# v's first convolution ahead of q's taps, a fourth v tap on VectorE, weight halves regrouped on ScalarE

## The chip, the cores and the metric

The kernel runs on all 8 cores of one Trainium2 chip. Each core takes one image of the batch of 8, and all of them read the same weights. The metric is the device time in microseconds of the slowest core.

## The reference

The input is x with shape (8, 128, 16, 16): 128 channels, 256 pixels an image. Three layers follow each other, each added to its input.

1. A group norm (32 groups), then a convolutional linear attention: a norm over the channels, and for q, k and v each a 1x1 convolution followed by a depthwise 3x3 convolution with 9 taps. q gets a softmax over the 16 channels of a head (8 heads), k a softmax over the pixels. Context = k times v transposed, per head; the output is q times context, silu, and a 1x1 convolution.
2. Attention over the 256 pixels as tokens: 16 window tokens, the others with a local band and one window token each.
3. A mixture of 8 experts (128 to 512 to 128, gelu), of which the top 2 are weighted by a softmax.

```
q = dwconv3x3(conv1x1(fm, wq1), wq_dw)
k = dwconv3x3(conv1x1(fm, wk1), wk_dw)
v = dwconv3x3(conv1x1(fm, wv1), wv_dw)
q = softmax(q, axis=-1) * scale;  k = softmax(k, axis=-2)
ctx = einsum('bnd,bne->bde', k, v);  out = einsum('bnd,bde->bne', q, ctx)
```

## The kernel before

One program is written out by hand for each engine; semaphores order them, and each engine works through its list in order. `P[i]` is the first half (256 columns) of PSUM bank i. The change lies in the first layer, in about the stretch from 11 to 26 us.

TensorE (PE) makes the first 1x1 convolutions of q and k (L460, L461) into P[5] and P[6], then q's depthwise convolution: a tap is a matmul of the shifted image with a diagonal matrix of the tap's weights (`depthwise`, L463), 128 pixels at a time. So there are 3 columns of taps (n) times 2 halves times 3 rows (y), and as each fp32 matmul is two instructions of PE, 12 instructions for each n. Before the first tap PE waits for `q_side_ready`, q's first convolution scaled by the norm on DVE (L988). v's first convolution (L477) stands between q's first and second column. v's taps on PE (L482) are two columns; the third column of v's taps, the pixels to the right, is computed elsewhere: `VALUE_TAPS` = taps 2, 5 and 8. ScalarE (ACT) computes the first of them from the shifted image into P[7] (L791), VectorE (DVE) the second and the third (`value_tap`, L1024), each adding to the one before; the last goes to `v_part`. PE turns ek (k's exponentials, L420), adds `v_part` transposed into v's bank (L487), turns qn (q after its softmax, L420 again), centres X (L494), and forms the context product (L498).

k's depthwise convolution is all on DVE (`key_tap`, L993) but for one tap on ACT (L787). DVE scales v's first convolution (L1012) between k's tap 4 and tap 5. Then comes q's softmax, in order: maximum (L1019), k's maximum (L1021), difference (L1023), v's tap 1, sum (L1032), reciprocal (L1034), v's tap 2, the product qn (L1037). ACT makes the exponentials of q and k in between (L794, L796).

The experts' weights are split in two halves for the third layer, 16 pieces: the high half of a piece is made on ACT (`high_weights`, L753), the low half on POOL behind it (`low_weights`, L906). ACT places the high halves between its other work: `high_weights(3, 6)` behind v's first tap, `(6, 8)` behind ek, `(8, 9)` behind the copy of v and the load of silu's table, `(9, 10)` behind silu. After that comes the norm of the second layer (`rsqrt(1, ...)`, L811), whose logarithm is L749. POOL waits for `aqs` (L1074), a tile of the second layer, before it goes on to the last pieces.

At the start and once more at L446 PE multiplies zeros (`keep_clock`, the dummies); the change leaves them.

Of the kernel before, what the change touches and what calls it, by code (L numbers as in the profile page):

```python
# [9 lines left out]
ALU = mybir.AluOpType  # L10
# [29 lines left out]
TAPS = 9  # L40
# [51 lines left out]
def hybrid_kernel(nc, x_d, const_d, rows_d, taps_d, conv_d, attn_d, bv_d, gate_b_d, expert_d, comb_d, out_d):  # L92
    with ExitStack() as ctx:
# [202 lines left out]

        VALUE_TAPS = (2, 5, 8)

# [116 lines left out]
        def _(pe):  # L415
# [44 lines left out]
            mm(P[5], tile(first_w, 0), xc[:, :], start=True, stop=True).then_inc(q_first, 1)  # L460
            mm(P[6], tile(first_w, 1), xc[:, :], start=True, stop=True).then_inc(k_first, 1)  # L461

            def depthwise(m, out, sides, n):  # L463

                x = SIDES[n]
                for half in range(2):
                    for y in range(3):
                        t = mm(tile(out, half), neighbours(sides[x], x, y, half), tile(diag[m], 3 * n + y),  # L468
                               start=(n == 0 and half == 0 and y == 0), stop=(m == 0 and n == 2 and y == 2), skip_group_check=True)
                return t  # L470

            for n in range(3):
                pe.wait_ge(diag_made, n + 1)
                pe.wait_ge(q_side_ready, n + 1)
                t = depthwise(0, P[0], q_side, n)
                if n == 0:
                    mm(P[7], tile(first_w, 2), xc[:, :], start=True, stop=True).then_inc(v_first, 1)  # L477
            t.then_inc(qT_ready, 1)
# [259 lines left out]
        def _(act):  # L738
# [52 lines left out]
            S(P[7], value_image(0), ACT.Copy, scale=value_weight(0)).then_inc(vt_part, 1)  # L791
            high_weights(3, 6)
            act.wait_ge(qd_ready, 1)
            S(P[0], P[0], ACT.Exp).then_inc(eq_ready, 1)  # L794
            act.wait_ge(kmax_ready, 1)
            S(ek[:, :], k[:, :], ACT.Exp, bias=negkmax[:, :], accum_out=ksum[:, :]).then_inc(ek_ready, 1)  # L796
            high_weights(6, 8)
            act.wait_ge(ekT_ready, 1)
# [3 lines left out]
            nc.scalar.preload_act_table_set("silu_and_others")  # L802
            high_weights(8, 9)

# [3 lines left out]
            S(parbias[:, :], const("parscale"), ACT.Copy, scale=col("bq")).then_inc(parbias_ready, 1)  # L808
            high_weights(9, 10)

# [147 lines left out]
        def _(dve):  # L958
# [49 lines left out]
            dve.wait_ge(taps_in, 16)  # L1008
            for t in (0, 2, 3, 4):
                key_tap(t)  # L1010
            dve.wait_ge(v_first, 1)
            V.tensor_tensor(side_image(v_side[1]), pixels(P[7]), pixels(rstd[:, :]), ALU.mult).then_inc(v_side_ready, 1)  # L1012
            for t in range(5, TAPS):
                key_tap(t)
            dve.wait_ge(kt_odd, TAPS // 2)
            dve.wait_ge(kt_even, TAPS // 2 + 1)
            V.tensor_tensor(k[:, :], P[1], k_acc[:, :], ALU.add).then_inc(k_ready, 1)
            dve.wait_ge(qT_ready, 1)
            V.tensor_reduce(qmax[:, :], heads(P[0]), AX.X, ALU.max).then_inc(qmax_ready, 1)  # L1019
# [3 lines left out]
            V.tensor_tensor(heads(P[0]), heads(P[0]), per_head(qmax), ALU.subtract).then_inc(qd_ready, 1)  # L1023
            def value_tap(i):  # L1024

                dve.wait_ge(vt_part, i)
                V.scalar_tensor_tensor(v_part[:, :] if i == len(VALUE_TAPS) - 1 else P[7], value_image(i), value_weight(i), P[7],
                                       ALU.mult, ALU.add).then_inc(vt_part, 1)

            value_tap(1)  # L1030
            dve.wait_ge(eq_ready, 1)
            V.tensor_reduce(qsum[:, :], heads(P[0]), AX.X, ALU.add).then_inc(q_norm, 1)  # L1032
            dve.wait_ge(q_norm, 1)
            V.reciprocal(qrec[:, :], qsum[:, :]).then_inc(q_norm, 1)  # L1034
            value_tap(2)
            dve.wait_ge(q_norm, 2)
# [230 lines left out]
```

## Time and profile before

| what | value |
|---|---|
| median of 3 runs | 71.62 us (71.47 to 71.94) |
| profiled execution, own time | 71.57 us |
| span of its slowest core (core 5) | 69.9 us |
| spans of its cores | 67.4 to 69.9 us |
| busy: PE, PE weight loads | 62.9 us (90%), 56.2 us (80%) |
| busy: DVE, ACT, POOL | 43.5 us (62%), 44.8 us (64%), 39.2 us (56%) |

Times in the rows are microseconds from the span's start on core 5. Busy time is from the first to the last cycle of an instruction; PE's matmuls overlap each other, and their ends are modelled. The chain that ended last goes back from the last instruction to whatever released each step; its pieces of PE end where the next step could go on, so they are set a little later than PE's own starts.

### The profile page before, as it was taken

The numbers are of one execution on the slowest core, as the hardware profiler recorded it, in microseconds if no ns is written. First come the engines' busy times: TensorE is split into PE (matmuls) and PEld (weight loads), VectorE is DVE, ScalarE is ACT, GpSimd is POOL, SyncE is SP. The second block draws the span as 40 slices with busy tenths as digits, with TensorE's granted clock in tenths as the row PEclk, the third lists the DMA queues.
The fourth block names the chain that finished last, engine by engine and source line by source line (L and its number), as shares of the span: only waits on it lengthen the run. The fifth ranks groups of instructions, "written<-read, shape, count | busy, mean of one in ns | idle before, by whom it ended". The sixth has DMA issues, their size and how long they took to land.

```text
span 69.9 us, 1750 instructions; the slowest of 8 cores (67.4 to 69.9 us)
## 1 busy us (share of the span) xinstructions
PE 62.9 (90%) x630; PEld 56.2 (80%) x630; DVE 43.5 (62%) x123; ACT 44.8 (64%) x108; POOL 39.2 (56%) x60
## 2 busy tenths in 40 slices
PE   5979899999999799998997959999999999999910
PEld 5959595999998556776996739999999999999900
DVE  2034234968964274857658037897598589999850
ACT  2402359929699876444869587988795968767000
POOL 3904999999999945199940770037600045649100
PEclk9999999999999999999999999999999999999999
DMA  0797999999970000000000000000002960000002
GB/s 0 221 165 185 330 293 292 303 330 337 332 285 14 0 0 0 5 14 0 0 0 9 0 0 0 0 0 9 0 5 67 315 222 11 0 0 0 0 0 75
DMA packets 2780, 6.67 MB, mean 96 GB/s; under 512 B 450, under 2 KB 979, under 8 KB 2772
## 3 DMA queue, kind: packets, MB, share of 16 engines
q1 hardware_dynamic: 2480, 6.42, 29.6%
q10 hardware_dynamic: 292, 0.15, 0.7%
q8 instruction: 5, 0.08, 0.5%
q14 instruction: 3, 0.02, 0.1%
HBM read 6.43 MB, written 0.14 MB: 94 GB/s over the span
## 4 chain that ended last, share of the span: by engine, by line
PE 77%; DVE 6%; ACT 6%; DMA 5%; issue 2%; DVEq 0%; ACTq 0%
PE bank L635 17%; PE bank L666 15%; PE bank L468 11%; DMA X<-in_x 5%; PE bank L581 1%; PE bank L420 1%; PE bank L460 1%; PE bank L690 1%; PE bank L461 1%; PE bank L450 1%; PE bank L454 1%; PE bank L629 1%; PE bank L622 1%; PE bank L522 1%; PE bank L519 1%
## 5 line engine op out<-in xcount | busy, mean ns | idle before, releaser
L910 POOL TENSOR_TENSOR w_split_lo<-expert,w_split_hi 128x512 fp32r<-128x512 f32 x13 | 16.2, 1268 | 4.2 <-ACT w_split_hi L758 4.2
L870 ACT ACTIVATE hid<-bank,expert 128x256 f32<-128x256 f32 x32 | 13.5, 474 | 4.0 <-PE bank L635 3.2
L1163 DVE TENSOR_TENSOR hid_split_lo<-hid,hid_split_hi 128x512 fp32r<-128x512 f32 (+1 forms) x17 | 11.5, 693 | 0.2
L954 POOL TENSOR_TENSOR X<-X,prod_y 128x256 f32<-128x256 f32 x6 | 5.4, 904 | 9.0 <-DVE prod_y L1170 8.6
L635 PE MATMUL bank<-hs_split_hi,w_split_hi 128*128 128x256 f32 x32 | 9.2, 290 | 0.8 <-DVE hs_split_hi L1138 0.8
L635 PE MATMUL bank<-hs_split_hi,w_split_lo 128*128 128x256 f32 x32 | 9.0, 283 | 0.0
L635 PE MATMUL bank<-hs_split_lo,w_split_hi 128*128 128x256 f32 x32 | 8.8, 285 | 0.0
L666 PE MATMUL bank<-hid_split_lo,w_split_hi 128*128 128x256 f32 x28 | 8.1, 291 | 0.0
L666 PE MATMUL bank<-hid_split_hi,w_split_hi 128*128 128x256 f32 x28 | 8.1, 289 | 0.0
L666 PE MATMUL bank<-hid_split_hi,w_split_lo 128*128 128x256 f32 x28 | 7.9, 283 | 0.0
L758 ACT ACTIVATE w_split_hi<-expert 128x512 fp32r<-128x512 f32 x13 | 7.7, 619 | 0.0
L635 PEld LDWEIGHTS bank<-hs_split_hi,w_split_hi 128*128 128x128 f32 x32 | 6.0, 189 | 1.1 <-POOL w_split_lo L910 1.1
L635 PEld LDWEIGHTS bank<-hs_split_hi,w_split_lo 128*128 128x128 f32 x32 | 6.0, 189 | 0.0
L635 PEld LDWEIGHTS bank<-hs_split_lo,w_split_hi 128*128 128x128 f32 x32 | 5.9, 189 | 0.0
L872 ACT ACTIVATE hid_split_hi<-bank,expert 128x256 fp32r<-128x256 f32 x12 | 5.8, 484 | 0.0
L468 PEld LDWEIGHTS bank<-diag,q_side 128*128 128x128 f32 x36 | 5.2, 228 | 0.7 <-POOL diag L901 0.7
L666 PEld LDWEIGHTS bank<-hid_split_hi,w_split_hi 128*128 128x128 f32 x28 | 5.3, 188 | 0.2 <-issue 0.2
L666 PEld LDWEIGHTS bank<-hid_split_lo,w_split_hi 128*128 128x128 f32 x28 | 5.3, 188 | 0.2
L1154 DVE CAST hid_split_hi<-hid 128x512 fp32r<-128x512 f32 (+1 forms) x11 | 4.4, 398 | 1.6 <-ACT hid L870 1.6
L468 PE MATMUL bank<-diag,q_side 128*128 128x128 f32 x36 | 5.4, 313 | 0.0
L666 PEld LDWEIGHTS bank<-hid_split_hi,w_split_lo 128*128 128x128 f32 x28 | 5.3, 189 | 0.0
L434 PE MATMUL bank<-const-float32-0.0 128*128 128x256 f32 x17 | 4.3, 437 | 0.8 <-PEq L1260 0.8
(262 smaller groups left out, 145.3 us busy)
## 6 DMA issues: line engine op xcount, KB each, us to landing
expert<-in_expert SPq DMA_DIRECT2D x8, 514.5 KB, 11.9
share<-comb_rows SPq DMA_DIRECT2D x4, 256.0 KB, 3.6
con<-in_const SPq DMA_DIRECT2D x1, 342.0 KB, 9.6
attn_w<-in_attn SPq DMA_DIRECT2D x1, 324.0 KB, 8.7
conv_w<-in_conv SPq DMA_DIRECT2D x1, 199.0 KB, 3.3
taps_w<-in_taps ACTq DMA_DIRECT2D x1, 137.0 KB, 3.4
X<-in_x SPq DMA_DIRECT2D x1, 128.0 KB, 3.2
out<-X SPq DMA_DIRECT2D x1, 128.0 KB, 1.7
```

The costliest lines, as they stand in the source:

```text
L420: t = transpose(dst[:, k * C:(k + 1) * C], tile(src, first + k), ident)
L434: mm(P[i], zero.broadcast_to([C, C]), zero.broadcast_to([C, PIX]), start=True, stop=True)
L468: t = mm(tile(out, half), neighbours(sides[x], x, y, half), tile(diag[m], 3 * n + y), start=(n == 0 and half == 0 and y == 0), stop=(m == ...
L635: return mm(P[f], tile(w_split[e][0][a], f), hs_split[b][:, :], start=(a, b) == PASSES[0], stop=(a, b) == PASSES[-1])
L666: t = mm(P[FT + e % Y_BANKS], tile(w_split[e][1][a], f), hid_split[e % 2][b][:, f * PIX:(f + 1) * PIX], start=(f == 0 and (a, b) == PASSES ...
L758: S(w_split[e][layer][0][:, :], raw_weight(e, layer), ACT.Copy).then_inc(w_hi, 1)
L870: S(hid[e % 2][:, pixel], P[f], ACT.Gelu, bias=b1(e, f)).then_inc(gelu_done, 1)
L872: S(hid_split[e % 2][0][:, pixel], P[f], ACT.Gelu, bias=b1(e, f)).then_inc(gelu_hi, 1)
L910: G.tensor_tensor(w_split[e][layer][1][:, :], raw_weight(e, layer), w_split[e][layer][0][:, :].bitcast(F32), ALU.subtract).then_inc(w_read ...
L954: G.tensor_tensor(X2[:, :], X2[:, :], prod_y[e % Y_BANKS][:, :], ALU.add).then_inc(added, 1)
L1154: V.tensor_copy(hid_split[e % 2][0][:, part], hid[e % 2][:, part]).then_inc(hid_hi, 1)
L1163: V.tensor_tensor(low, hid[e % 2][:, part], high.bitcast(F32), ALU.subtract).then_inc(hid_lo, 1)
```

## The change

v's first convolution goes ahead of q's taps on PE. One more tap of v, tap 6, leaves PE for DVE: `VALUE_TAPS` gets a fourth entry, and PE's second column of v's taps has two rows instead of three. On DVE the scaling of v's image moves ahead to behind k's tap 2; v's taps 1, 2 and 3 run one behind the other after q's difference and ahead of q's sum, where before tap 1 stood there and the last tap between q's reciprocal and qn. PE's wait ahead of L487 is for as many parts as there are entries, now 4. On ACT the high halves are regrouped: two instead of three behind v's first tap, one instead of two behind ek, two instead of one behind v's copy, two instead of one behind silu.

```diff
--- before.py
+++ after.py
@@ -294,7 +294,7 @@
             at = 1 + (y + half * HALF) * HW + x - 1
             return t[:, at:at + C]
 
-        VALUE_TAPS = (2, 5, 8)
+        VALUE_TAPS = (2, 5, 8, 6)
 
         def value_weight(i):
             return v_taps[:, VALUE_TAPS[i]:VALUE_TAPS[i] + 1]
@@ -459,12 +459,13 @@
             pe.wait_ge(xc_rest, 1)
             mm(P[5], tile(first_w, 0), xc[:, :], start=True, stop=True).then_inc(q_first, 1)
             mm(P[6], tile(first_w, 1), xc[:, :], start=True, stop=True).then_inc(k_first, 1)
+            mm(P[7], tile(first_w, 2), xc[:, :], start=True, stop=True).then_inc(v_first, 1)
 
             def depthwise(m, out, sides, n):
 
                 x = SIDES[n]
                 for half in range(2):
-                    for y in range(3):
+                    for y in range(3 if (m, n) != (1, 1) else 2):
                         t = mm(tile(out, half), neighbours(sides[x], x, y, half), tile(diag[m], 3 * n + y),
                                start=(n == 0 and half == 0 and y == 0), stop=(m == 0 and n == 2 and y == 2), skip_group_check=True)
                 return t
@@ -473,8 +474,6 @@
                 pe.wait_ge(diag_made, n + 1)
                 pe.wait_ge(q_side_ready, n + 1)
                 t = depthwise(0, P[0], q_side, n)
-                if n == 0:
-                    mm(P[7], tile(first_w, 2), xc[:, :], start=True, stop=True).then_inc(v_first, 1)
             t.then_inc(qT_ready, 1)
             for n in range(2):
                 pe.wait_ge(diag_made, 3 + n + 1)
@@ -789,24 +788,24 @@
             side_copies(v_side, v_side_ready)
             act.wait_ge(v_side_ready, 3)
             S(P[7], value_image(0), ACT.Copy, scale=value_weight(0)).then_inc(vt_part, 1)
-            high_weights(3, 6)
+            high_weights(3, 5)
             act.wait_ge(qd_ready, 1)
             S(P[0], P[0], ACT.Exp).then_inc(eq_ready, 1)
             act.wait_ge(kmax_ready, 1)
             S(ek[:, :], k[:, :], ACT.Exp, bias=negkmax[:, :], accum_out=ksum[:, :]).then_inc(ek_ready, 1)
-            high_weights(6, 8)
+            high_weights(5, 6)
             act.wait_ge(ekT_ready, 1)
             S(ekT[:, :], P[4], ACT.Copy).then_inc(ekT_copied, 1)
             act.wait_ge(vT_ready, 1)
             S(vT[:, :], P[2], ACT.Copy).then_inc(vT_copied, 1)
             nc.scalar.preload_act_table_set("silu_and_others")
-            high_weights(8, 9)
+            high_weights(6, 8)
 
             act.wait_ge(lin_ready, 1)
             S(silu[:, :], P[7], ACT.Silu).then_inc(silu_ready, 1)
             nc.scalar.preload_act_table_set("natural_log_exp_and_others")
             S(parbias[:, :], const("parscale"), ACT.Copy, scale=col("bq")).then_inc(parbias_ready, 1)
-            high_weights(9, 10)
+            high_weights(8, 10)
 
             rsqrt(1, rstd2[:, :], P[1])
 
@@ -1006,33 +1005,35 @@
 
             dve.wait_ge(kpad_ready, 1)
             dve.wait_ge(taps_in, 16)
-            for t in (0, 2, 3, 4):
+            for t in (0, 2):
                 key_tap(t)
             dve.wait_ge(v_first, 1)
             V.tensor_tensor(side_image(v_side[1]), pixels(P[7]), pixels(rstd[:, :]), ALU.mult).then_inc(v_side_ready, 1)
-            for t in range(5, TAPS):
+            for t in range(3, TAPS):
                 key_tap(t)
             dve.wait_ge(kt_odd, TAPS // 2)
             dve.wait_ge(kt_even, TAPS // 2 + 1)
             V.tensor_tensor(k[:, :], P[1], k_acc[:, :], ALU.add).then_inc(k_ready, 1)
+
+            def value_tap(i):
+
+                dve.wait_ge(vt_part, i)
+                V.scalar_tensor_tensor(v_part[:, :] if i == len(VALUE_TAPS) - 1 else P[7], value_image(i), value_weight(i), P[7],
+                                       ALU.mult, ALU.add).then_inc(vt_part, 1)
+
             dve.wait_ge(qT_ready, 1)
             V.tensor_reduce(qmax[:, :], heads(P[0]), AX.X, ALU.max).then_inc(qmax_ready, 1)
             dve.wait_ge(k_ready, 1)
             V.tensor_reduce(negkmax[:, :], k[:, :], AX.X, ALU.max, negate=True).then_inc(kmax_ready, 1)
             dve.wait_ge(qmax_ready, 1)
             V.tensor_tensor(heads(P[0]), heads(P[0]), per_head(qmax), ALU.subtract).then_inc(qd_ready, 1)
-            def value_tap(i):
-
-                dve.wait_ge(vt_part, i)
-                V.scalar_tensor_tensor(v_part[:, :] if i == len(VALUE_TAPS) - 1 else P[7], value_image(i), value_weight(i), P[7],
-                                       ALU.mult, ALU.add).then_inc(vt_part, 1)
-
             value_tap(1)
+            value_tap(2)
+            value_tap(3)
             dve.wait_ge(eq_ready, 1)
             V.tensor_reduce(qsum[:, :], heads(P[0]), AX.X, ALU.add).then_inc(q_norm, 1)
             dve.wait_ge(q_norm, 1)
             V.reciprocal(qrec[:, :], qsum[:, :]).then_inc(q_norm, 1)
-            value_tap(2)
             dve.wait_ge(q_norm, 2)
             V.tensor_tensor(heads(qn[:, :]), heads(P[0]), per_head(qrec), ALU.mult).then_inc(qn_ready, 1)
             dve.wait_ge(ek_ready, 1)
```

## Rows read from the trace of the kernel before

**Rows 1.** The page's chain that ended last: shares of the span by engine.

```profile
PE 77%; DVE 6%; ACT 6%; DMA 5%; issue 2%; DVEq 0%; ACTq 0%
```

**Rows 2.** The chain in order of time: start us, us, what.

```profile
10.92 0.85 PE bank L461 x2
...
14.27 0.43 PE bank L477 x2
14.71 5.36 PE bank L468 x48
20.07 0.22 PE bank L420 x2
20.28 0.45 PE bank L487 x4
20.73 0.22 PE bank L420 x2
...
24.99 0.70 PE bank L522 x2
```

**Rows 3.** Timeline of PE: start us, us, engine line op out<-in xcount.

```profile
10.72 1.06 PE L461 MATMUL bank<-xc,first_w 128*128 128x256 f32 x2
11.76 2.51 PE L468 MATMUL bank<-diag,q_side 128*128 128x128 f32 x12
```

**Rows 4.** Timeline of DVE, 11 to 20.6 us; in brackets idle before, releaser.

```profile
11.19 0.43 DVE L988 TENSOR_TENSOR q_side<-bank,rstd 128x256 f32<-128x256 f32 x1 [1.82 <-ACT rstd L776]
...
14.74 0.43 DVE L1012 TENSOR_TENSOR v_side<-bank,rstd 128x256 f32<-128x256 f32 x1 [0.67 <-PE bank L477]
...
17.42 0.42 DVE L1019 TENSOR_REDUCE qmax<-bank 128x16 f32<-128x256 f32 x1 [0.15 <-PE bank L468]
...
18.09 0.42 DVE L1023 TENSOR_TENSOR bank<-bank,qmax 128x256 f32<-128x256 f32 x1
18.42 0.48 DVE L1027 SCALAR_TENSOR_TENSOR bank<-v_side,conv_w,bank 128x256 f32<-128x256 f32 x1
18.95 0.42 DVE L1032 TENSOR_REDUCE qsum<-bank 128x16 f32<-128x256 f32 x1
19.41 0.25 DVE L1034 RECIPROCAL qrec<-qsum 128x16 f32<-128x16 f32 x1
19.57 0.39 DVE L1027 SCALAR_TENSOR_TENSOR v_part<-v_side,conv_w,bank 128x256 f32<-128x256 f32 x1
19.88 0.42 DVE L1037 TENSOR_TENSOR qn<-bank,qrec 128x256 f32<-128x256 f32 x1
```

**Rows 5.** Timeline of ACT, 19 to 26.5 us.

```profile
19.32 1.14 ACT L758 ACTIVATE w_split_hi<-expert 128x512 fp32r<-128x512 f32 x2
...
20.77 0.38 ACT L801 ACTIVATE vT<-bank 128x256 f32<-128x256 f32 x1
21.17 1.28 ACT L802 ACT_TABLE_LOAD   x1
...
23.28 0.38 ACT L806 ACTIVATE silu<-bank 128x256 f32<-128x256 f32 x1 [0.18 <-PE bank L514]
...
26.19 0.47 ACT L749 ACTIVATE rstd<-bank,eps 128x256 f32<-128x256 f32 x1 [0.40 <-PE bank L524]
```

**Rows 6.** Timeline of DVE and PE around ak_raw.

```profile
27.48 0.41 DVE L1062 TENSOR_TENSOR ak_raw<-bank,rstd 128x256 f32<-128x256 f32 x1
...
28.22 0.70 PE L554 MATMUL bank<-X,center 128*128 128x256 f32 x2
```

**Rows 7.** Timeline of POOL, 25 to 30 us.

```profile
25.87 1.26 POOL L910 TENSOR_TENSOR w_split_lo<-expert,w_split_hi 128x512 fp32r<-128x512 f32 x1 [0.91 <-ACT w_split_hi L758]
29.39 0.61 POOL L926 CAST w_split_hi<-expert 128x512 fp32r<-128x512 f32 x1 [2.27 <-DVE aqs L1074]
```

**Rows 8.** Stages: from:to us, busy of PE, PEld, DVE, ACT, POOL, PEclk.

```profile
23.00:24.00 1.00, 0.55 (x4) 0.28 (x3) 0.17 (x1) 0.80 (x3) 1.00 (x2) 1.00 0.00 0
```

## The prediction

> **What bounds the kernel now.** I read four views in this order. The shares of the chain of waits come first: TensorE (PE) holds 77% of the chain that ended last, VectorE (DVE) and ScalarE (ACT) 6% each [rows 1]. So a change that is worth anything must shorten PE's part of the chain or avoid adding a wait to it. Next, the chain in order of time around the change [rows 2]: the reader should see that from k's first convolution to v's transposed product there is one unbroken run of PE pieces. q's and v's taps take 5.36 us in one piece of 48 instructions, 0.112 each. Behind them come ek's turn at 20.07, the product that adds DVE's share of v at 20.28, qn's turn at 20.73 to 20.95. Nothing in this stretch waits for DVE or ACT: PE is the bound, and DVE arrives with some margin.
>
> The same rows show TensorE's lower level. A 128x256 first convolution takes 0.85 us in the chain for k and 0.43 us for v, the same shape three microseconds later [rows 2]: the first stands at 1.2 GHz, the second at 2.4. PE had been working without a long break from the first convolutions on when it rose.
>
> Third, PE's own starts [rows 3]: k's first convolution begins at 10.72, so with 0.85 us it has issued by 11.57, but q's first tap starts only at 11.76. That is 0.19 us of idle PE. It is waiting for q's scaled image, which DVE ends at 11.19 + 0.43 = 11.62 [rows 4].
>
> Fourth, DVE's timeline [rows 4]. From q's maximum (call its start Q, 17.42, which follows the end of q's taps) to the end of qn the chain is: maximum, difference at Q + 0.67, tap 1 of v at Q + 1.00, sum at Q + 1.53, reciprocal at Q + 1.99, the last v tap at Q + 2.15, qn from Q + 2.46 to Q + 2.88. The last tap costs nothing there: it fills the time in which qn waits for the reciprocal. The spacing shows two prices. An operation that does not need the one just before it follows after about 0.31 to 0.33 us (difference to tap 1, last tap to qn) though each is 0.39 to 0.42 long; one that needs it starts after the whole duration plus 0.04 (sum to reciprocal: 0.46 for 0.42).
>
> **The change, part by part.** *v's first convolution ahead of q's taps* (two PE instructions). It starts at 11.57 and fills the 0.19 us wait. The same columns are issued before q's last tap in either order, so the move costs nothing else; the idle it removes lies at the lower level, where work takes twice as long, so the end of q's taps moves forward by half of it, 0.10 us, at the least, and by all of it, 0.19, if the level is already up. I take 0.15, for the first tap after a wait also pays a start-up that now goes. Then Q is 17.27. The earlier v lets DVE scale v's image without its 0.67 us of idle [rows 4], and k is there about that much earlier; but DVE already waited for Q (idle 0.15 before the maximum), so this is worth nothing more. ACT's copies of v's sides and its first v tap move forward into ACT's idle time.
>
> *Two of v's tap matmuls leave PE* (four instructions): 4 x 0.112 = 0.45 us off PE's run [rows 2]. If nothing else bound, v's product would come 0.60 us earlier, at 19.68.
>
> *A fourth tap on DVE, and both later taps ahead of q's sum.* This is where I expect the gain to go. Tap 2 needs tap 1, tap 3 needs tap 2: each starts 0.48 + 0.04 = 0.52 after the one before. So tap 1 is at Q + 1.00, tap 2 at Q + 1.52, tap 3 at Q + 2.04, the sum 0.31 later at Q + 2.35 (q's exponential, done before the old sum at Q + 1.53, is no limit), the reciprocal at Q + 2.81, qn at Q + 2.81 + 0.25 + 0.04 = Q + 3.10, its end at Q + 3.52. Before it was Q + 2.88. qn is 0.64 us later against Q, 0.49 on the clock: 20.79 instead of 20.30. The reciprocal's wait, which hid a tap, is now empty.
>
> *What PE does then.* Tap 3's result is there at 17.27 + 2.04 + 0.39 = 19.70, just when PE comes, so v's product runs from 19.74 with a start-up. The row of a 128x256 product that starts after a wait has 0.70 where the running one has 0.43 [rows 2]: 0.27 of start-up, with 0.04 between. v's product ends at 19.74 + 0.45 + 0.27 = 20.46 (before: 20.73). Then qn's turn waits, and X's centring, the context and all that follows queue behind it on PE. The turn ends at 20.79 + 0.04 + 0.22 + 0.27 = 21.32; before it ended at 20.95 [rows 2]. From there to the end everything is the same chain: **+0.37 us**.
>
> *High halves on ACT.* They are moved past four things. One fewer ahead of q's exponential (ACT idle there before anyway), one instead of two behind ek; two instead of one behind the table load that follows v's copy; two instead of one after silu. v's copy starts at 20.50 and ends at 20.88, the table load lasts 1.28 to 22.18, two halves take 1.14 to 23.32 [rows 5]. silu can start at 23.28 + 0.37 = 23.65: 0.33 of margin. Behind silu ACT was ready 0.40 before the logarithm of the second norm; now with a half more, 0.52, it is 0.12 late [rows 5]. That logarithm's result comes to PE through ak_raw, which ended at 27.48 + 0.41 = 27.89 for a product that started at 28.22 [rows 6]: 0.29 of slack, so I take 0, at most 0.12. POOL's low halves follow the high ones. The last one before aqs ran from 25.87 to 27.13, released by ACT; now the last high half but one ends near 26.2 (ACT's old readiness, 25.79, and 0.37), and two low halves of 1.26 behind it end near 28.7, still ahead of the wait for aqs, which idled POOL for 2.27 us until 29.39 [rows 7]. No DMA is issued or moved.
>
> **Sum.** The profiled execution has its own time of 71.57, so 71.57 + 0.37 = 71.94; the median, 71.62, is 0.05 above it. I write 71.95. Bounds: the gain at Q lies between 0.10 and 0.19, the logarithm costs between 0 and 0.12. That gives +0.33 to +0.54. On the low side, if held taps followed like free ones (0.33), it is 0: next part.
>
> **A rule against the sum.** Rows 4 price a dependent operation at its whole duration plus 0.04, not 0.33. The Trainium skill, "VectorE: DVE Perf Modes", section "The DRAIN you can't avoid", says that the pipe is flushed after every operation and that a semaphore between two of them costs nothing extra. By that rule a dependent tap would cost no more than an independent one, and the sum would be the second case below. The trace speaks against it, 0.46 against 0.33.
>
> **The rivals.**
> - *No change* (0.14). The dependent taps follow at 0.33: taps at Q + 1.33 and Q + 1.66, sum 1.97, reciprocal 2.43, qn 2.72 to 3.14, that is 20.41; the turn ends at 20.41 + 0.53 = 20.94 against 20.95. Time 71.56. For it: free operations do this. Against it: sum to reciprocal.
> - *PE stays the bound* (0.07). qn comes in time after all and the whole 0.15 + 0.45 is kept: 71.57 - 0.60 = 70.97. It needs qn's end 0.5 us earlier than worked out. Nothing in rows 4 offers that.
> - *The clock falls* (0.05), the case on the slower side. PE now stands still before v's product and, for about 0.4 us, before qn's turn, ahead of the standstill before silu that it has anyway. If the level fell to 1.2 GHz there, the work from the turn to silu's input, about 2.1 us, would double (0.43 to 0.85 for one product): 71.94 + 2.0, about 73.9. It decides only if these pauses together are too much. Against it: in the slice of 23 to 24 us PE was busy only 0.55 of the time and the granted clock stayed 1.00, 2.4 GHz [rows 8].
>
> **How the numbers follow.** The forecast, 71.95 with 71.75 to 72.2 as its own bounds (the sum's, and the 0.05 to the median), gets 0.62. The remaining 0.12 is the forecast with a margin used up that I counted as free: ACT late at silu, the logarithm's slack gone, up to about 72.6. The range 71.3 to 72.5 takes in the second case and most of the last; it leaves out the gain and the fall of the clock. A measurement here tells about 1% (0.7 us) from no change. Faster by that needs less than 70.9, and the gain at 70.97 stands at that limit: 0.06. Slower by that needs over 72.3: the clock, the used-up margins and the forecast's upper tail, 0.15. Within: 0.79.
>
> **What would show it.** In the changed kernel: q's first tap straight behind v's first convolution, without idle; Q a little earlier than before against k's first convolution; tap 1 to tap 2 to tap 3 at 0.52; the turn of qn waiting for DVE in PE's rows, with 0.3 to 0.5 us of idle; silu still released by PE, not by ACT's own queue. The prediction is wrong if taps follow at 0.33, if PE runs unbroken into qn's turn, or if silu starts directly behind a high half.

## The result and the profile after

The changed kernel takes 72.21 us (median of 20 runs, 71.8 to 72.97) where the kernel before, run on the same chip, takes 71.67 (20 runs, 70.96 to 72.12). The ratio is 1.0088, with an interval of 1.0061 to 1.0115: 0.63 us slower, between 0.44 and 0.82. The forecast was 71.95, which is 0.37 above the profiled execution of before. So the sign was right and the size too small by 0.26. A ratio leaves out the executions in the chip's slower state while a median takes all of them, so the two need not agree: the medians alone differ by 0.54.

The profiled execution after has its own time of 72.16 us, 0.59 above that of before. Its slowest core is core 6, with a span of 70.4 us (before: core 5, 69.9).

The first view is the page's chain that ended last, shares by engine, of the kernel after:

```profile
PE 65%; DVE 16%; ACT 6%; DMA 5%; issue 4%; DVEq 0%; ACTq 0%
```

It answers to [rows 1]: PE has lost 12 points and DVE has won 10. A part of that is not the change's, since at the end of this core's span the chain runs over DVE from 62.6 us on, where in before's it stays on PE until 66.6. The part that is the change's is seen in the same chain in order of time (start us, us, what):

```profile
11.03 0.85 PE bank L461 x2
11.89 0.85 PE bank L462 x2
12.74 4.57 PE bank L469 x36
17.31 0.02 issue
17.33 0.42 DVE qmax L1025
17.75 0.33 DVE negkmax L1027
18.08 0.34 DVE bank L1029
18.42 0.40 DVE bank L1021
18.82 0.03 issue
18.84 0.50 DVE bank L1021
19.34 0.03 issue
19.37 0.48 DVE v_part L1021
19.85 0.35 DVE qsum L1034
20.20 0.02 issue
20.22 0.27 DVE qrec L1036
20.48 0.02 issue
20.51 0.43 DVE qn L1038
20.94 0.04 issue
20.99 0.44 PE bank L420 x2
```

In [rows 2] this stretch was one unbroken run of PE. Now the chain leaves PE at the end of q's taps and runs for 3.6 us through DVE, over maximum, difference, three taps, sum, reciprocal and qn, and comes back to PE only at qn's turn. It no longer matters that PE has four instructions fewer. v's taps on PE (L469 for v_side) are no longer in the chain at all. q's 36 tap instructions stand in one piece straight behind v's first convolution (L462): the 0.19 us hole of [rows 3] is gone.

The timeline of the same core (start, length, engine, line, operation, output<-inputs, shapes; in brackets the idle time before and who ended it):

```profile
10.82 1.06 PE L461 MATMUL bank<-xc,first_w 128*128 128x256 f32 x2
...
17.33 0.42 DVE L1025 TENSOR_REDUCE qmax<-bank 128x16 f32<-128x256 f32 x1 [0.72 <-PE bank L469]
...
18.33 1.00 DVE L1021 SCALAR_TENSOR_TENSOR bank<-v_side,conv_w,bank 128x256 f32<-128x256 f32 x2
...
19.77 0.42 DVE L1034 TENSOR_REDUCE qsum<-bank 128x16 f32<-128x256 f32 x1
...
20.99 0.44 PE L420 MATMUL bank<-ident,qn 128*128 128x128 f32 x2 [0.37 <-DVE qn L1038]
21.05 1.28 ACT L801 ACT_TABLE_LOAD   x1
...
22.35 1.15 ACT L757 ACTIVATE w_split_hi<-expert 128x512 fp32r<-128x512 f32 x2
...
23.67 0.39 ACT L805 ACTIVATE silu<-bank 128x256 f32<-128x256 f32 x1 [0.17 <-PE bank L513]
```

Two distances sum it up. From the start of k's first convolution (10.82) to the start of q's maximum (17.33) it is 6.51 us; before it was 17.42 - 10.72 = 6.70 [rows 3, 4]: 0.19 less. This distance is no clean measure, since it also depends on when the core's clock rose: in the same execution it is 5.50 us on core 0 and 6.67 on cores 3 and 7. From q's maximum to silu it is 23.67 - 17.33 = 6.34; before it was 23.28 - 17.42 = 5.86 [rows 4, 5]: 0.48 lost. This second distance is the same within 0.02 on all cores of the kernel before and on seven of eight of the kernel after (on core 0 it is 6.91, since ACT's high half ahead of q's exponential waits there for its load of weights), so it is the measure that the experiments below use. The net of the two is +0.29 on these two cores. The first product of the experts comes 18.65 us behind silu, before 18.63, so up to there nothing more is lost.

### The profile page after: what moved, and what is told of

Its sections match the earlier page's. It is cut to its first block, busy times and chain, and to the rows that moved or that the text cites. A ratio compares the mean times of both kernels' runs of the same rounds, so it can differ in the third digit from the quotient of the medians.

```text
span 70.4 us, 1743 instructions; the slowest of 8 cores (68.0 to 70.4 us)
## 1 busy us (share of the span) xinstructions
PE 62.9 (89%) x626; PEld 56.2 (80%) x626; DVE 44.2 (63%) x124; ACT 44.8 (64%) x108; POOL 39.0 (55%) x60
## 2 busy tenths in 40 slices
DMA packets 2780, 6.67 MB, mean 95 GB/s; under 512 B 450, under 2 KB 979, under 8 KB 2772
## 4 chain that ended last, share of the span: by engine, by line
PE 65%; DVE 16%; ACT 6%; DMA 5%; issue 4%; DVEq 0%; ACTq 0%
PE bank L634 15%; PE bank L665 13%; PE bank L469 6%; DMA X<-in_x 5%; DVE prod_y L1171 3%; DVE bank L1021 1%; PE bank L580 1%; PE bank L420 1%; PE bank L460 1%; DVE hid_split_lo L1164 1%; PE bank L461 1%; PE bank L462 1%; PE bank L454 1%; PE bank L450 1%; DVE X L1232 1%
## 5 line engine op out<-in xcount | busy, mean ns | idle before, releaser
L469 PEld LDWEIGHTS bank<-diag,q_side 128*128 128x128 f32 x36 | 4.9, 218 | 0.2
L469 PE MATMUL bank<-diag,q_side 128*128 128x128 f32 x36 | 4.8, 298 | 0.0
```

## The experiments

Each ratio is to the kernel before, run beside it on the same chip. The medians of before were 71.73 in the first group of four (34 runs), 71.78 in the second (28) and 71.68 in the third (33).

**1. The changed kernel once more,** with no edit, as the yardstick of its group.

> The changed kernel once more, unedited, beside the kernel before. Theory A (DVE's order: the two dependent taps ahead of q's sum hold qn's turn): the loss is the same in every execution, about 0.4 to 0.5 us, ratio 1.005 to 1.007; q's maximum to silu takes 6.34 us on every core, 5.86 before. Theory B (the clock: PE's new pauses ahead of v's product and qn's turn let TensorE fall to its lower level in some executions): ratio 1.008 or more, and some core shows a fall of the granted clock after 20 us that no core of the kernel before shows.

Measured: 72.25, ratio 1.0073 [1.0031, 1.0115]. The loss repeats. In this execution the slowest core is core 0 (70.3 us), and it shows something that the first profile did not. By stages (from:to us; busy of PE, PEld, DVE, ACT, POOL; granted clock; DMA):

```profile
27.00:29.00 2.00, 2.00 (x71) 1.51 (x72) 1.69 (x7) 1.08 (x3) 0.96 (x2) 1.00 0.01 4
29.50:32.50 3.00, 3.00 (x64) 2.53 (x64) 1.22 (x4) 1.22 (x4) 2.92 (x3) 0.50 0.03 8
```

Between 29.5 and 32.5 us the granted clock is 0.50, that is 1.2 GHz, and PE's products double. PE's own rows on core 0:

```profile
27.56 0.70 PE L553 MATMUL bank<-X,center 128*128 128x256 f32 x2
...
30.49 1.06 PE L562 MATMUL bank<-attn_w,hn 128*128 128x128 f32 x4
...
33.45 0.68 PE L571 MATMUL bank<-pwT,avn 128*128 128x128 f32 x4
```

and on core 4 of the same execution, whose clock stayed at 1.00:

```profile
28.11 0.70 PE L553 MATMUL bank<-X,center 128*128 128x256 f32 x2
...
32.94 0.61 PE L571 MATMUL bank<-pwT,avn 128*128 128x128 f32 x4
```

From X's product (L553) to the attention's second one (L571) core 0 takes 33.45 - 27.56 = 5.89 us, core 4 takes 4.83. A core on which this happens loses 1.06 us. Ahead of the fall PE had not stood still (busy 2.00 us of the 2.00 in the first row): it had worked through products whose operands have one row (bv, L502 and L533) and some sixty of 32x32 (L542).

**2. The move of v's first convolution alone,** in the kernel before.

```diff
             mm(P[6], tile(first_w, 1), xc[:, :], start=True, stop=True).then_inc(k_first, 1)
+            mm(P[7], tile(first_w, 2), xc[:, :], start=True, stop=True).then_inc(v_first, 1)
...
-                if n == 0:
-                    mm(P[7], tile(first_w, 2), xc[:, :], start=True, stop=True).then_inc(v_first, 1)
```

> The kernel before with one edit: v's first convolution ahead of q's taps on PE. Three taps of v, DVE's and ACT's orders as before. Theory A: q's taps end 0.10 to 0.19 us earlier and nothing is added, so 71.5, ratio 0.998. Rival: v's earlier convolution at the lower level delays q's first taps by its 0.85 us and costs up to 0.4 us: ratio 1.005.

Measured: 71.22, ratio 0.9961 [0.9925, 0.9996], a gain of 0.28 us, between 0.03 and 0.54. Timeline of its slowest core:

```profile
10.93 1.06 PE L461 MATMUL bank<-xc,first_w 128*128 128x256 f32 x2
...
12.64 4.74 PE L469 MATMUL bank<-diag,q_side 128*128 128x128 f32 x36
...
17.42 0.42 DVE L1018 TENSOR_REDUCE qmax<-bank 128x16 f32<-128x256 f32 x1 [0.71 <-PE bank L469]
```

First convolution to maximum: 6.49 us, about as in the changed kernel. Maximum to silu: 5.86, as in the kernel before. So the move does no harm, and the loss is in the rest. How much the move alone gains is left wide by the interval; the section on the prediction works out about 0.1 us from the rows.

**3. The third tap behind q's sum,** where DVE waits for the reciprocal.

```diff
             value_tap(2)
-            value_tap(3)
             dve.wait_ge(eq_ready, 1)
             V.tensor_reduce(qsum[:, :], heads(P[0]), AX.X, ALU.add).then_inc(q_norm, 1)
+            value_tap(3)
             dve.wait_ge(q_norm, 1)
```

> The changed kernel with DVE's order edited: tap 1, tap 2, q's sum, tap 3, q's reciprocal, qn, so that tap 3 fills the sum's wait. Theory A (a dependent operation waits 0.04 past the whole duration, a free one follows after 0.33): qn ends 3.2 us behind the start of q's maximum instead of 3.60, the product's turn comes 0.35 to 0.4 us earlier, time 0.35 us below the changed kernel, ratio to before about 1.000 to 1.002. Rival (PE or ACT takes over as the bound at once): under 0.1 us gained, ratio 1.005 or more. Theory B: the pause ahead of the turn gets short, so a gain beyond 0.4 us.

Measured: 72.19, ratio 1.0027 [0.9987, 1.0068]. qn ends at Q + 3.33 instead of Q + 3.60, as it should; but maximum to silu is 6.27, only 0.07 less than 6.34. ACT's timeline on core 3:

```profile
22.49 1.15 ACT L757 ACTIVATE w_split_hi<-expert 128x512 fp32r<-128x512 f32 x2
...
23.55 0.36 ACT L805 ACTIVATE silu<-bank 128x256 f32<-128x256 f32 x1
```

There is no idle time ahead of silu any more, and no releaser: it starts behind the second high half, 0.20 later after its product (L513) than in the changed kernel (0.92 against 0.72). So 0.20 of DVE's 0.27 is lost to ACT's queue, and the rival that had ACT take over came true. The regrouped high halves are the next bound, less than 0.2 us behind DVE. The third tap is not free in its new place either: without it (experiment 8) qn ends at Q + 3.08, so it costs 0.25 there, against 0.52 ahead of the sum.

**4. Taps 1 and 2 ahead of q's maximum.**

```diff
+            value_tap(1)
+            value_tap(2)
             dve.wait_ge(qT_ready, 1)
...
-            value_tap(1)
-            value_tap(2)
             value_tap(3)
```

> The changed kernel with v's taps 1 and 2 ahead of q's maximum on DVE, where it stands idle 0.72 us, and tap 3 between q's difference and q's sum. Theory A: qn ends about 2.9 us behind q's maximum, as before the change, PE runs unbroken into qn's turn and keeps the 0.45 us of the two tap matmuls and the 0.15 of the move: 71.1, ratio 0.991 to 0.994. Rival (DVE late with q's maximum, since tap 2 ends behind the last q tap; each tenth costs a tenth): ratio 0.996 to 1.000. Rival (the freed time is lost further on, at ACT's two halves ahead of silu): silu starts directly behind a high half, ratio 0.996.

Measured: 71.92, ratio 0.9996 [0.9961, 1.003]. qn ends at Q + 2.68, earlier than in the kernel before (Q + 2.88). Maximum to silu is 5.72, but silu again starts behind a high half, 0.96 after its product. So the loss behind the maximum comes from the taps' place in DVE's order: with two of the three out of the way between maximum and qn, it is gone. But the maximum itself is now late, as the first rival had it: it starts 0.7 to 1.3 us behind PE's first v tap on seven of eight cores, where in the changed kernel it is 0.2 to 0.3, and the expected ratio of 0.991 to 0.994 was missed.

**5. The same, with the high halves grouped 3, 1, 1, 2** (behind v's first tap, ek, v's copy and silu).

```diff
-            high_weights(3, 5)
+            high_weights(3, 6)
...
-            high_weights(5, 6)
+            high_weights(6, 7)
...
-            high_weights(6, 8)
+            high_weights(7, 8)
```

> The kernel with taps 1 and 2 ahead of q's maximum, and its high halves regrouped: three behind v's first tap, one behind ek, one behind the table load, two behind silu. In the run with taps 1 and 2 first, silu started straight behind a high half, 0.96 us after the start of its input's last product where it is 0.72 elsewhere. Theory A (a second bound, ACT's halves ahead of silu, holds what DVE's order gives back): silu is released by PE again, q's maximum to silu takes 5.48 us (5.72 there, 5.86 before), time 0.2 to 0.25 us less than there, ratio to before 0.993 to 0.997. Rival (the halves are covered, the loss lies further on): same time as there, ratio 0.999 to 1.000.

Measured: 71.69, ratio 0.9992 [0.9959, 1.0026]. The gain that was expected did not come. Core 1 first, then core 4:

```profile
14.85 1.95 PE L469 MATMUL bank<-diag,v_side 128*128 128x128 f32 x16
...
15.20 1.00 DVE L1021 SCALAR_TENSOR_TENSOR bank<-v_side,conv_w,bank 128x256 f32<-128x256 f32 x2
...
16.11 0.42 DVE L1027 TENSOR_REDUCE qmax<-bank 128x16 f32<-128x256 f32 x1
```

```profile
22.59 0.38 ACT L805 ACTIVATE silu<-bank 128x256 f32<-128x256 f32 x1 [0.19 <-PE bank L513]
```

silu is released by PE again, and maximum to silu is 5.48, 0.38 better than before. But the maximum itself is late. On core 1 PE begins v's taps at 14.85, so q's taps are done by then, while q's maximum starts only at 16.11: DVE is still busy with k and the two taps. From k's first convolution it takes about 6.6 us on every core, where in the kernel after it is 5.5 to 6.7, depending on when the core's clock rose. What the order wins behind the maximum it gives back ahead of it on the cores with an early rise. That the slower cores gained so little is explained only in part: on core 4, one of the two slowest, DVE waits 0.84 us further on for a load (`share`, see experiment 6), and on core 7, the other, the clock fell as in experiment 1.

**6. The changed kernel with before's grouping of the high halves,** 3, 2, 1, 1.

```diff
-            high_weights(3, 5)
+            high_weights(3, 6)
...
-            high_weights(5, 6)
+            high_weights(6, 8)
...
-            high_weights(6, 8)
+            high_weights(8, 9)
...
-            high_weights(8, 10)
+            high_weights(9, 10)
```

> The changed kernel with the high halves grouped as before the change (three, two, one, one). Theory A: DVE's order is the bound and leaves ACT 0.3 us of margin ahead of silu, so no change against the changed kernel, ratio to before 1.005 to 1.009. Rival (the regrouped halves cost 0.12 or more at the logarithm of the second norm or at silu): 0.1 to 0.3 us less, ratio 1.002 to 1.005.

Measured: 72.62 (4 runs), ratio 1.011 [1.0078, 1.0143]; no gain. ACT on core 6:

```profile
23.63 0.39 ACT L805 ACTIVATE silu<-bank 128x256 f32<-128x256 f32 x1 [0.69 <-PE bank L513]
```

ACT now stands still for 0.69 us ahead of silu (0.17 in the changed kernel), and maximum to silu is still 6.33. The grouping costs the changed kernel nothing: DVE is its bound there, and ACT only the one behind it.

This profile shows a second thing besides the clock that makes a core late outside the stage. DVE's first product of the third layer waits for the load of `share`, each expert's share per pixel; on core 6:

```profile
58.00 0.48 DVE L1171 SCALAR_TENSOR_TENSOR prod_y<-bank,expert,share 128x256 f32<-128x256 f32 x1 [1.63 <-DMA share<-comb_rows]
```

On core 3 of this execution it waits not at all for that load. From the attention's second product (L571) to the end core 6 takes 37.9 us, core 3 36.8. The kernel before has such waits too, up to 1.06 us on five cores of its profile, so they need not be the change's; but whether the changed kernel meets them more often was not tried.

**7. The changed kernel with full rows:** the tiles bv and minus_pad get 128 rows, of which 127 are zero, instead of one, so that no product on PE has an operand of one row.

```diff
-        minus_pad = sb("minus_pad", 1, NG * C)
-        bv = sb("bv", 1, C)
+        minus_pad = sb("minus_pad", C, NG * C)
+        bv = sb("bv", C, C)
...
-                mm(bank[7][:, k * C:(k + 1) * C], ones[0:1, :], bv[:, :], start=(k == 0), stop=False, skip_group_check=True)
+                mm(bank[7][:, k * C:(k + 1) * C], ones[:, :], bv[:, :], start=(k == 0), stop=False, skip_group_check=True)
...
+            act.wait_ge(filled, 6)
+            act.dma_start(minus_pad[0:1, :], rows_d).then_inc(rows_in, 16)
+            act.dma_start(bv[0:1, :], bv_d).then_inc(rows_in, 16)
...
+            V.memset(bv[:, :], 0.0).then_inc(filled, 1)
+            V.memset(minus_pad[:, :], 0.0).then_inc(filled, 1)
```

> The changed kernel, but bv and the key mask, which are single rows, lie in tiles of 128 rows of which the others are zero, so the six products with them on PE have operands of full height; same columns, same count, same result. Theory B (part of the loss is the fall of the granted clock near 29 us, which follows a stretch of PE in which these one-row products stand): no execution of a core shows a fall after 25 us, no core with one fall has a span of 70.5 us or more (14 of 256 core executions of the changed kernel had), time 0.1 to 0.3 us below the changed kernel, ratio to before 1.004 to 1.007. Rival (the fall has nothing to do with these products): falls as often, ratio 1.007 to 1.010.

Measured: 71.56, ratio 0.9971 [0.9946, 0.9997]. PE on core 4 of experiment 1, with one row, and on the slowest core here:

```profile
25.88 0.59 PE L524 MATMUL bank<-xc,attn_w 128*128 128x256 f32 x2
26.40 0.71 PE L502 MATMUL bank<-bv,minus_pad 1*128 1x128 f32 x4
27.04 0.51 PE L427 MATMUL bank<-masks,ident_rounded 128*128 128x256 f32 x2
27.47 0.71 PE L533 MATMUL bank<-bv,ones 1*128 1x128 f32 x4
```

```profile
26.14 0.59 PE L524 MATMUL bank<-xc,attn_w 128*128 128x256 f32 x2
26.57 0.61 PE L502 MATMUL bank<-bv,minus_pad 128*128 128x128 f32 x4
26.93 0.49 PE L427 MATMUL bank<-masks,ident_rounded 128*128 128x256 f32 x2
27.25 0.61 PE L533 MATMUL bank<-bv,ones 128*128 128x128 f32 x4
28.11 0.70 PE L553 MATMUL bank<-X,center 128*128 128x256 f32 x2 [0.25 <-DVE ak_raw L1066]
```

Four instructions with one row take 0.64 us from start to next start, the same four with 128 rows 0.36. From L524 to X's product (L553) it is 28.11 - 25.88 = 2.23 against 28.11 - 26.14 = 1.97, and now PE waits 0.25 there for DVE. So two things came with this edit: 0.26 us less on the path, and no fall of the clock at about 29 us in its profiled execution. The ratio is lower than either expectation had it and doesn't part the two; experiments 9 and 10 are for that.

**8. The changed kernel without the fourth tap.**

```diff
-        VALUE_TAPS = (2, 5, 8, 6)
+        VALUE_TAPS = (2, 5, 8)
...
-                    for y in range(3 if (m, n) != (1, 1) else 2):
+                    for y in range(3):
...
-            value_tap(3)
```

> The changed kernel without the fourth tap: three entries, PE's second column of v's taps with three rows, DVE with taps 1 and 2 ahead of q's sum; the move of v's first convolution, the place of v's scaling and the halves as in the changed kernel. Theory A: qn ends 3.0 us behind the start of q's maximum (3.60 with the fourth tap, 2.88 before), PE is the bound again and q's maximum to silu takes 5.86 as before; with the move's 0.1 to 0.2 us the time is 71.5, ratio 0.997 to 0.999, 0.5 us below the changed kernel. Rival (the order alone, both taps ahead of the sum, already holds qn's turn): 72.0, ratio 1.004.

Measured: 71.68, ratio 0.9994 [0.9959, 1.0029]; against the changed kernel's 1.0073 and 1.0088 it is about 0.6 us less. The rows show 0.24 of that between maximum and silu (6.34 to 6.10); the rest stands in no row of the stage. qn ends at Q + 3.08, one held tap earlier than Q + 3.60. The 5.86 that was expected from maximum to silu came out as 6.10 on seven of eight cores, since silu starts behind a high half:

```profile
21.98 1.15 ACT L757 ACTIVATE w_split_hi<-expert 128x512 fp32r<-128x512 f32 x2
...
23.03 0.36 ACT L805 ACTIVATE silu<-bank 128x256 f32<-128x256 f32 x1
```

That is the same second bound as in experiment 3, and I had left it out of this expectation.

**9 and 10. Full rows in the kernel before, and in the changed kernel again,** side by side. In both the edit is that of experiment 7.

```diff
-        bv = sb("bv", 1, C)
+        bv = sb("bv", C, C)
...
```

> The kernel before with the full-height operands alone (bv and the key mask in tiles of 128 rows, zeros but for the first). Theory C (the change costs 0.35 to 0.5 us by DVE's order, and the rest because the fall near 29 us comes to cores that are late anyway): without falls the two kernels differ by DVE's order alone, so this runs at 0.991 to 0.993 of the kernel before, 0.3 to 0.45 us below the changed kernel with the same operands. Rival D (the falls cost the same in both kernels, DVE's order costs all of the 0.6): 0.988 to 0.990, 0.6 us or more below. Rival E (nearly all of the loss is the falls): 0.994 to 0.997, within 0.2 us.

> The changed kernel with the full-height operands once more, on the chip and beside the runs of the kernel before with the same operands. Ratio to before 0.996 to 0.998, as in its first run. No core execution with a mean granted clock under 0.96, none with one fall and a span of 70 us or more. Its distance to the kernel before with the same operands is what theories C, D and E differ on: 0.3 to 0.45 us, 0.6 or more, under 0.2.

Measured: before with full rows 71.36, ratio 0.9942 [0.9907, 0.9976]; the changed kernel with full rows 71.69, ratio 1.0019 [0.9985, 1.0054]. They are 0.0077 apart, 0.55 us; with experiment 7 averaged in, 0.0053, 0.38 us. Maximum to silu is 5.86 and 6.33, so the loss in the stage is untouched by this edit, as it should be. The changed kernel's ratio was expected at 0.996 to 0.998. The stage's loss alone, or that and a little more, fits the distance; even the whole 0.6 us is inside the intervals, so they are too wide to say how much went with the falls of the clock.

A count helps here, over all executions of the changed kernel and of experiments 7, 9, 10 and 12, and those of the kernel before that ran beside the experiments. It takes the cores with a span of 70.3 us or more and a mean clock of 0.96 to 0.985, which is one recorded stretch at the lower level: 12 of 760 core executions in the kernel before, 18 of 256 in the changed kernel, none of 368 in the four kernels with full rows. So the kernel before has such falls too, in 11 of 95 executions, but the changed kernel has them in 16 of 32. Core executions with a mean clock under 0.96, two low stretches, are 78 of 760, 31 of 256 and 1 of 368. The changed kernel's 16 executions with such a fall average 72.50 us, the other 16 72.01; the kernel before without them averages 71.69, all of its executions 71.75. Without the falls the two kernels are 0.31 us apart, with them 0.50.

**11. Experiments 5 and 7 together.**

```diff
-            high_weights(3, 5)
+            high_weights(3, 6)
...
+            value_tap(1)
+            value_tap(2)
             dve.wait_ge(qT_ready, 1)
...
-        bv = sb("bv", 1, C)
+        bv = sb("bv", C, C)
```

> The changed kernel with v's taps 1 and 2 ahead of q's maximum, halves regrouped 3, 1, 1, 2, and full-height operands. Theory C: q's maximum to silu 5.48 us, no falls, 0.5 us or more below the changed kernel with full-height operands: ratio 0.988 to 0.992. Rival (the earlier cores run into each other at the load of the share rows, whose product with the first expert's output starts up to 1.5 us late on some cores): ratio 0.994 to 0.997.

Measured: 71.18, ratio 0.9964 [0.9928, 1.0001]. Maximum to silu is 5.48, but DVE is late with the maximum as in experiment 5: on core 6 PE begins v's taps at 16.13, q's maximum starts at 16.96. Nothing is won over experiment 9, which has none of the change. The ratio lies where the rival had it: DVE waits for `share` on seven of eight cores of this execution, 0.90 us on core 6 and 1.03 at most. The falls of the clock are absent, as expected, so they are not what takes the gain here.

**12. The move alone (2) with full rows (7).**

```diff
             mm(P[6], tile(first_w, 1), xc[:, :], start=True, stop=True).then_inc(k_first, 1)
+            mm(P[7], tile(first_w, 2), xc[:, :], start=True, stop=True).then_inc(v_first, 1)
...
-        bv = sb("bv", 1, C)
+        bv = sb("bv", C, C)
```

> The kernel before with v's first convolution ahead of q's taps, and full-height operands; nothing else of the change. Theory C: 0.15 us below the kernel before with the same operands, ratio 0.988 to 0.991. Rival (the move's gain was scatter): the same as that kernel.

Measured: 71.18, ratio 0.9937 [0.99, 0.9975]. This is faster than both kernels: 0.45 us under before, about 1.1 us under the changed one. Experiment 9 without the move has 0.9942, so that the move's own 0.1 to 0.2 us can't be told here.

## Why the prediction came out as it did

**The move of v's first convolution.** Taken at 0.15, bounds 0.10 to 0.19. The idle is gone, and the distances are shorter by 0.19 in the rows of after and 0.21 (6.70 - 6.49) in those of experiment 2. But a part of that is when the clock rose. At 0.112 us for a tap at the higher level and twice that at the lower, q's first 12 taps before (starts from 11.76 to v's convolution at 14.11) put the rise 3.05 us behind the start of k's first convolution; after, all 36 taps (12.53 to v's first tap at 17.13) put it at 2.85. An earlier rise by 0.20 saves half of it, 0.10. So the move itself is worth about 0.1 us by this estimate, the lower bound, and in experiment 2 the same working gives 0.09. That the measured distance came out at the upper bound was luck.

**The held taps.** Taken at 0.52 apart; the rows after have starts at 18.33, 18.84 and 19.37, that is 0.51 and 0.53. An operation that waits for the one just before it starts after that one's whole length and about 0.03 more. With it falls the rival "no change", whose taps followed at 0.33. The Trainium skill, "VectorE: DVE Perf Modes", section "The DRAIN you can't avoid", reports eight copies that took the same time with a semaphore behind each and with one behind the last only. Carried over to held taps, as the prediction's rival does, that differs from this trace, and the measurement decides.

**Tap 3 and qn.** This term was mis-sized. I took 0.39 for the tap that writes v_part, from [rows 4]; in its new place it took 0.48, and the sum followed it 0.40 later instead of 0.31. So the sum started at Q + 2.44 and not Q + 2.35, and qn ended at Q + 3.60 instead of Q + 3.52. In experiment 3, where that tap stands behind the sum, it also took 0.47. Why it was shorter behind the reciprocal is open. The right price stood in the trace of the kernel before, where k's taps follow each other unheld:

```profile
15.09 0.48 DVE L1002 SCALAR_TENSOR_TENSOR bank<-kpad,taps_w,bank 128x256 f32<-128x256 f32 x1
15.47 0.48 DVE L1005 SCALAR_TENSOR_TENSOR bank<-kpad,taps_w,bank 128x256 f32<-128x256 f32 x1
```

The next starts at 15.87, so an unheld operation follows such a tap after 0.38 to 0.40 and a held one after 0.51 to 0.53: being held costs about 0.13, not 0.2.

**The old place of the last tap.** The prediction reads from [rows 4] that it cost nothing between reciprocal and qn. It did cost: reciprocal to qn is 0.47 there (19.41 to 19.88) and 0.29 in the kernel after (20.22 to 20.51), so the tap took 0.18 of the path. The sum's own terms have this right, as they put 0.25 + 0.04 there.

**PE's wait for qn.** Forecast 0.3 to 0.5 us of idle; it measured 0.37. Right.

**ACT's margin at silu.** Forecast 0.33, measured 0.17. silu was still released by PE, so it cost nothing in this kernel, as experiment 6 shows. But as a judgement of how near the next bound lay it was off: v's copy started at 20.65 (Q + 3.32), where I had 20.50 (Q + 3.23), and so the table load and the two halves came 0.15 later.

**POOL.** Its last low half ahead of `aqs` ended at 28.75, where I had 28.7, and it then waited 1.04 us. Nothing to pay, as forecast. The second norm's logarithm started 2.94 behind silu (26.61), before 2.91, and cost nothing either.

**The sum.** +0.37 was forecast for the stage and +0.29 is what the rows of the two profiled cores show. With the move at 0.10, as at an equal rise of the clock, the stage comes to +0.38: 0.10 gained, 0.57 more from Q to the end of qn's turn (21.43 - 17.33 = 4.10, before 20.95 - 17.42 = 3.53; forecast 0.52), and 0.09 less from there to silu (23.67 - 21.43 = 2.24, before 2.33; forecast 0). That this is so near to 0.37 is in part luck, since three errors cancel. The step that failed is "from there to the end everything is the same chain". Up to the experts it held between the two profiled executions (18.65 and 18.63 us from silu); over the runs it did not. Of the 0.63 us, some 0.25 to 0.34 lie outside the stage.

What the runs show for that remainder is a fall of PE's clock to 1.2 GHz at about 29 us on some cores of the changed kernel, at 1.06 us for a core that has it (experiment 1). Falls near that place were also in the profiled executions of experiments 3, 4, 5 and 6, at 28.3 to 29.4 us, on a core each. A time here is that of the slowest of eight cores, so one core is enough. I had such a case as the third rival, but put it at PE's wait ahead of v's product and qn's turn, where the granted clock stayed at 1.00 in the rows after, and priced it at 2.0 us. The place and the price were wrong. That the falls make up the remainder is an inference: without the executions that the count marks the kernels are 0.31 us apart, near the stage's share, and with full rows the gap is narrower, but the intervals don't prove it. The late load of `share` (experiment 6) is a rival that was not tried. Why the changed kernel has more falls at 29 us than the kernel before is open: the change edits no instruction of PE behind silu.

**The chances.** By the bound of 1% the result, 0.88% slower, is no change; by its interval it is slower. The median, 72.21, stands at the upper edge of the forecast's own bounds, 71.75 to 72.2.

## What to carry to other kernels

Taking work off the engine that is the bound pays only if the engine that gets it has room in its own chain of dependent steps, and that is read from the rows at that place and not from its busy share: DVE was busy 62% of the span and yet a tap of 0.48 us, held by the one before it, went into the path in full. Independent operations belong into the waits of a dependent chain, where they cost less but not nothing (the last tap 0.18 us between reciprocal and product, 0.25 between sum and reciprocal in experiment 3, 0.52 behind another tap); dependent ones don't belong one behind the other into it. Where a second bound stands 0.2 us behind the first, a mend of the first loses a part of its worth there (0.27 earlier and 0.07 won in experiment 3, 0.52 earlier and 0.24 won in experiment 8), so its rows are read before the mend is priced.

## What was not expected of the hardware

Products on PE whose operands have one row are slower than the same products with 128 rows: four instructions take 0.64 us against 0.36, and zero rows cost nothing that shows. In the kernel before this gained 0.42 us (experiment 9, 0.17 to 0.67), of which 0.26 stand in the rows of experiment 7.

PE's clock fell to 1.2 GHz at about 29 us in some executions though PE had not stood still just ahead of it (busy 2.00 us of the 2.00 from 27 to 29 in experiment 1). Among what PE did there were one-row and 32x32 products. In the four kernels with full rows no core execution of 368 has a fall by the count above. Which of the two, the rows or the shorter path, keeps it away was not tried apart.

The granted clock of the early stretch can't always be read from the page. Its row of 40 slices, of the kernel after on core 6:

```profile
PEclk9999999999999999999999999999999999999999
```

It reads 9 throughout, yet the first convolution at 11.03 takes 0.85 us in the chain, where a product of the same shape takes 0.43 in [rows 2] once the level has risen. The length of a product tells the level there, not this row.
